# A decoder layer on one core: cross-attention in 64-row halves, the router's two weights as one, and a new order of work in each pass

### What is the reference?

```python
x = x + attn(layernorm(x))                # 16 heads of 16
# cross-attention: 4 query heads of 64, one shared key/value head of 64
xn = rmsnorm(layernorm(x), s);  mn = rmsnorm(ctx, s)
q = rope(einsum('BTD,NDH->BTNH', xn, q_w)) * 64 ** -0.5
k, v = rope(mn @ kv_w[0]), mn @ kv_w[1]
p = softmax(where(mask, q @ k.T, -2.38e38))
x = x + einsum('BTNH,NHD->BTD', p @ v, out_w)
# router: 8 experts, the best one alone; exact gelu
h = layernorm(x)
logits = (h @ w_red) @ (wg / norm(wg)).T  # 256 -> 16 -> 8
x = x + expert[argmax(logits)](h) * max(softmax(logits))
```

### Which lines change?

- Queries and keys of cross-attention are laid over all 128 rows: two query heads one above the other, and the keys twice. Each product over 65 rows becomes two over 64 rows, one on each half of the array, each for half of the columns. The key transposes write the keys twice, from a copy of the rotated keys that VectorE writes twice.
- The mask leaves the 65th row. For the maximum it is added by two bfloat16 matmuls (ones times `mask_add`); for the scores it is a bias of the exponential, one value for each context row, made by three matmuls of one column.
- Probabilities times values is turned round: four heads times three context tiles, each with 112 columns of probabilities as weights and 65 columns of values moving. Its result needs no copy and no four transposes.
- The router's two matrices are multiplied once, ahead; each pass does one product with 8 columns in place of two products and a copy.
- Self-attention takes the bank pairs in the other order (V), and each engine's list of steps in a pass is new.

```diff
-        kxT = carve(R, [S])
-        qxT = carve(R, [G * T])
+        kxT = carve(P, [S + KT])
+        qxT = carve(P, [GP * T])
         vx = carve(KP, [KT, R])
-        mask_row = carve(R, [S], U8)
+        mask_rows = carve(P, [S], U8)
+        mask_add = carve(P, [S + KT], BF16)
+        first_row = carve(P, [2], BF16)
...
-        krot = carve(KP, [KT, GD])
+        krot = carve(KP, [KT, 2, GD])
         enc = carve(T, [D])
         encT = carve(P, [KC, T])
-        pvxT = carve(R, [G * T])
-        redT = carve(HD, [T])
...
+        V = [U[1], U[0]]
...
+                pe.wait_ge(Z["act_mask"], b + 1)
                 for t in range(KT):
-                    mm = turn(kxT_ps[:, KP * t:KP * t + KP], krot[:, t, :], KP, GD)
+                    mm = turn(kxT_ps[:, KP * t:KP * t + KP], krot[:, t, :, :].rearrange("p a d -> p (a d)"), KP, P)
+                for t in range(KT):
+                    mm = pe.matmul(kxT_ps[:, S + t:S + t + 1], mask_add[:, KP * t:KP * t + P], first_row[:, 0:1],
+                                   start=True, stop=True)
                 mm.then_inc(Z["pe_kT"], 1)
...
-                    pe.wait_ge(Z["act_xexp"], KT * (b - 1))
+                    pe.wait_ge(Z["act_xexp"], KT * (b - 2) + 2 + c)
...
-                for g in range(G):
-                    mm = turn(qxT_ps[:, g * T:(g + 1) * T], qrot[:, g * GD:(g + 1) * GD], T, GD)
+                for c in range(GP):
+                    mm = turn(qxT_ps[:, c * T:(c + 1) * T], qrot[:, c * P:(c + 1) * P], T, P)
                 mm.then_inc(Z["pe_qT"], 1)
...
-                    pe.wait_ge(Z["act_sexp"], KC * (b + 1) + u + 1)
+                    pe.wait_ge(Z["act_sexp"], KC * (b + 1) + 2 - u)
                 for n in range(2):
-                    g = 2 * u + n
-                    mm = pe.matmul(U[u][0:T, n, 0:S], top(qxT[:, g * T:(g + 1) * T]), top(kxT[:, :]),
-                                   start=True, stop=True)
+                    rows = slice(GD * n, GD * n + GD)
+                    pe.matmul(U[u][0:T, n, 0:S], top(qxT[rows, u * T:(u + 1) * T]), top(kxT[rows, 0:S]),
+                              start=True, stop=False)
+                for n in range(2):
+                    rows = slice(GD * n, GD * n + GD)
+                    mm = pe.matmul(U[u][0:T, n, 0:S], ones[rows, 0:T], mask_add[rows, 0:S], start=False, stop=True)
                 mm.then_inc(Z["pe_xmax"], 1)
...
+            def xs_region(t, n):
+
+                return U[t % 2][0:KP, n, GW * (t // 2):GW * (t // 2) + GW]
+
+            def cross_scores(t):
+                for n in range(2):
+                    rows = slice(GD * n, GD * n + GD)
+                    pe.matmul(xs_region(t, n), kxT[rows, KP * t:KP * t + KP], qxT[rows, :], start=True, stop=False)
+
+            def cross_shift(t):
+                for n in range(2):
+                    mm = pe.matmul(xs_region(t, n), ones[0:T, 0:KP], neg_diagx[:, GW * n:GW * n + GW],
+                                   start=False, stop=True)
+                mm.then_inc(Z["pe_xexp"], 1)
+
             def cross_exp(b):
+                pe.wait_ge(Z["dve_xmax"], 2 * (b + 1))
+                cross_scores(0)
+                cross_scores(1)
                 pe.wait_ge(Z["pool_Dx"], b + 1)
-                for t in range(KT):
-                    dst = U[t // 2][0:KP, t % 2, 0:G * T]
-                    pe.matmul(dst, kxT[:, KP * t:KP * t + KP], qxT[:, :], start=True, stop=False)
-                    mm = pe.matmul(dst, ones[0:T, 0:KP], neg_diagx, start=False, stop=True)
-                    mm.then_inc(Z["pe_xexp"], 1)
+                cross_shift(0)
+                cross_shift(1)
+
+            def cross_exp_last(b):
+                pe.wait_ge(Z["act_xexp"], KT * b + 1)
+                cross_scores(2)
+                cross_shift(2)
...
-                for t in range(KT):
-                    mm = pe.matmul(pvxT_ps, vx[:, t, :], probx[:, t, :], start=(t == 0), stop=(t == KT - 1))
+                for g in range(G):
+                    at = GW * (g % 2) + T * (g // 2)
+                    for t in range(KT):
+                        mm = pe.matmul(pvx_ps[:, g, :], probx[:, t, at:at + T], vx[:, t, :],
+                                       start=(t == 0), stop=(t == KT - 1))
                 mm.then_inc(Z["pe_xpv"], 1)
-
-            def pvx_turn(b):
-                pe.wait_ge(Z["act_pvx"], b + 1)
-                for g in range(G):
-                    mm = turn(pvx_ps[:, g, :], pvxT[:, g * T:(g + 1) * T], R, T)
-                mm.then_inc(Z["pe_pvx"], 1)
...
-            def router_red(b):
+            def router_logits(b):
                 pe.wait_ge(Z["act_x3T"], b + 1)
                 for c in range(KC):
-                    mm = pe.matmul(redT_ps, wred[:, c, :], xn3T[:, c, :], start=(c == 0), stop=(c == KC - 1))
-                mm.then_inc(Z["pe_red"], 1)
-
-            def router_logits(b):
-                pe.wait_ge(Z["act_red"], b + 1)
-                pe.matmul(logit_ps, redT[:, :], wgT[:, :], start=True, stop=True).then_inc(Z["pe_logit"], 1)
+                    mm = pe.matmul(logit_ps, xn3T[:, c, :], wlog[:, c, :], start=(c == 0), stop=(c == KC - 1))
+                mm.then_inc(Z["pe_logit"], 1)
...
             def iteration(i, N_on=True, S_on=True, C_on=True, L_on=True, R_on=True, Q_on=True):
-
-
                 N, S, C, L, R, Q = i + 2, i + 1, i, i - 1, i - 2, i - 3
-                if C_on:
-                    self_pv(C, 0)
                 if L_on:
                     cross_max(L, 1, C_on)
+                if C_on:
+                    self_pv(C, 0)
+                if C_on:
+                    self_pv(C, 1)
                 if Q_on:
                     router_count(Q)
-                if C_on:
-                    self_pv(C, 1)
                 if S_on:
                     qk(S)
                 if C_on:
...
                 if C_on:
                     kv(C)
                 if L_on:
-                    cross_pv(L, C_on)
+                    cross_exp_last(L)
+                if S_on:
+                    self_max(S, 0)
                 if C_on:
                     x2_turn(C)
-                if S_on:
-                    self_max(S, 0)
-                if C_on:
-                    q_proj(C)
                 if S_on:
                     self_max(S, 1)
                 if L_on:
-                    pvx_turn(L)
-                if C_on:
-                    k_turn(C)
-                if S_on:
-                    v(S)
-                if C_on:
-                    q_turn(C)
+                    cross_pv(L, C_on)
+                if S_on:
+                    self_scores(S)
+                if S_on:
+                    self_shift(S, 0)
+                if C_on:
+                    q_proj(C)
                 if L_on:
                     enc_turn(L)
+                if C_on:
+                    k_turn(C)
+                if S_on:
+                    self_shift(S, 1)
+                if L_on:
+                    out_proj(L)
+                if C_on:
+                    q_turn(C)
                 if R_on:
                     x3_turn(R, C_on)
                 if S_on:
-                    self_scores(S)
-                    self_shift(S, 0)
-                if L_on:
-                    out_proj(L)
-                if R_on:
-                    router_red(R)
-                if S_on:
-                    self_shift(S, 1)
+                    v(S)
                 if R_on:
                     router_logits(R)
-                if C_on:
-                    cross_max(C, 0, S_on)
                 if N_on:
                     x_turn(N)
+                if C_on:
+                    cross_max(C, 0, S_on)
...
+            for c in range(KC):
+                mm = pe.matmul(wlog_ps[:, c, :], wredT[:, c, :], wgT[:, :], start=True, stop=True)
+            mm.then_inc(Z["wlog_pe"], 1)
+            pe.wait_ge(Z["wlog_dve"], 1)
...
+            def cross_exp(b, tiles):
                 act.wait_ge(Z["pe_xpv"], b)
-                for t in range(KT):
+                act.wait_ge(Z["act_kxT"], b + 1)
+                for t in tiles:
                     act.wait_ge(Z["pe_xexp"], KT * b + t + 1)
-                    act.activation(probx[:, t, :], U[t // 2][0:KP, t % 2, 0:G * T], ACT.Exp,
-                                   scale=GD ** -0.5).then_inc(Z["act_xexp"], 1)
-
-            def red_copy(b):
-                act.wait_ge(Z["pe_red"], b + 1)
-                act.wait_ge(Z["pe_logit"], b)
-                copy(redT[:], redT_ps).then_inc(Z["act_red"], 1)
-
-            def pvx_copy(b):
-                act.wait_ge(Z["pe_xpv"], b + 1)
-                act.wait_ge(Z["pe_pvx"], b)
-                copy(pvxT[:], pvxT_ps).then_inc(Z["act_pvx"], 1)
...
+            def mask_op(b):
                 act.wait_ge(Z["ld_mask"], 16 * (b + 1))
-                act.activation(kxT[GD:R, :], mask_row[GD:R, :], ACT.Copy, bias=-BIG, scale=BIG)\
+                act.wait_ge(Z["pe_xmax"], 2 * b)
```

(167 more changed lines are left out.)

35 lines of the change are left out of this document (17 added, 18 removed).

### What does the profiler show before the change?

One profiled execution on the slowest core, in us unless ns is written; L12 is line 12 of the kernel. 1 busy time (PEld: TensorE's weight loads), 2 busy tenths in 40 slices (PEclk: granted clock), 3 DMA queues, 4 the chain that ended last, 5 costly groups with the idle time before them and its releaser, 6 DMA issues.

```text
span 976.2 us, 23660 instructions
## 1 busy us (share of the span) xinstructions
PE 909.7 (93%) x6575; PEld 670.6 (69%) x6576; DVE 523.0 (54%) x1591; ACT 486.8 (50%) x1381; POOL 327.3 (34%) x495
## 2 busy tenths in 40 slices
PE   3899999999999999999999999997599999999994
PEld 2666666666666666666666666653389999999993
DVE  4567677666766667666776667752322232222221
ACT  2455555555555655556555565542144554455441
POOL 2223333333333333333333333320224434344331
PEclk9999999999999999999999999997599999999998
DMA  4222232222322233221221112423111211111110
GB/s 136 86 83 69 75 109 70 83 67 82 104 67 83 67 89 96 69 81 46 64 57 49 58 47 69 134 69 139 53 56 52 56 49 54 53 45 55 50 49 14
DMA packets 37850, 69.10 MB, mean 71 GB/s; under 512 B 11378, under 2 KB 23137, under 8 KB 37442
## 3 DMA queue, kind: packets, MB, share of 16 engines
q1 hardware_dynamic: 31762, 55.92, 19.9%
q0 software_dynamic: 6064, 12.89, 4.4%
HBM read 57.24 MB, written 12.46 MB: 71 GB/s over the span
## 4 chain that ended last, share of the span: by engine, by line
PE 77%; DVE 7%; issue 4%; ACT 3%; POOL 0%; DMA 0%; DVEq 0%; ACTq 0%; SPq 0%; POOLq 0%
PE pair L688 13%; PE bank L698 12%; PE pair L513 8%; PE bank L541 7%; PE bank L442 6%; PE pair L499 5%; PE bank L411 4%; PE bank L455 3%; DVE arena L1003 3%; PE bank L526 3%; PE pair L505 3%; PE bank L559 3%; PE bank L402 2%; PE pair L489 2%; PE pair L514 2%
## 5 line engine op out<-in xcount | busy, mean ns | idle before, releaser
L731 ACT ACTIVATE arena<-bank 128x224 f32<-128x224 f32 (+7 forms) x387 | 147.0, 405 | 210.1 <-PE bank L402 96.7
L688 PEld LDWEIGHTS pair<-arena 128*128 128x128 f32 x1120 | 130.4, 192 | 4.5 <-ACT arena L731 2.8
L1304 POOL TENSOR_SCALAR_AFFINE_SELECT mem<-arena 112x896 bf16<-112x896 f32 x64 | 64.7, 1010 | 204.6 <-DVE arena L1003 181.1
L688 PE MATMUL pair<-arena 128*128 128x128 f32 x1120 | 130.9, 275 | 2.3 <-ACT arena L731 2.3
L698 PE MATMUL bank<-mem,arena 128*128 x560 | 126.8, 380 | 1.5 <-ACT arena L911 1.5
L698 PEld LDWEIGHTS bank<-mem,arena 128*128 128x128 f32 x560 | 103.8, 190 | 14.4 <-issue 1.9
L402 PE MATMUL bank<-ident,arena 112*128 112x112 f32 (+4 forms) x736 | 97.8, 260 | 15.7 <-DVE arena L944 11.8
L911 ACT ACTIVATE arena<-pair,arena 128x128 f32<-128x128 f32 x280 | 76.0, 382 | 59.6 <-PE bank L698 57.9
L402 PEld LDWEIGHTS bank<-ident,arena 112*128 112x128 f32 (+4 forms) x736 | 75.6, 131 | 41.4 <-issue 33.2
L513 PE MATMUL pair<-arena 65*125 65x448 f32 x192 | 90.8, 554 | 3.4 <-POOL neg_diagx L1313 3.4
L1214 DVE COPY arena<-mem 128x1024 f32 x35 | 24.3, 694 | 114.0 <-PE pair L688 113.0
(11 more groups left out here) (132 smaller groups left out, 1468.3 us busy)
## 6 DMA issues: line engine op xcount, KB each, us to landing
arena<-in_ctx SPq DMA_DIRECT2D x32, 375.0 KB
ctxT<-in_ctxT SPq DMA_DIRECT2D x32, 375.0 KB, 3.2
mem<-in_w SPq DMA_DIRECT2D x20, 512.0 KB, 6.5
mem<-in_w SPq DMA_DIRECT2D x2, 3072.0 KB, 12.6
mem<-in_x SPq DMA_DIRECT2D x32, 112.0 KB, 5.8
x_rows<-arena SPq DMA_DIRECT2D x32, 112.0 KB, 2.3
x_rows<-mem SPq DMA_DIRECT2D x32, 112.0 KB, 3.5
arena<-in_b SPq DMA_DIRECT2D x1, 1024.0 KB, 5.0
```

Source lines behind the costliest of these rows:

```text
L688: mm = pe.matmul(hT_ps[odd][:, k, :], w1_now[:, c, P * k:P * k + P], xsT[:, c, :], start=(c == 0), stop=(c == KC - 1))
L731: return act.activation(dst, src, ACT.Copy)
L1304: pool.affine_select(neg_diag[:, HC * c:HC * c + HC, :], nm[:, HC * c:HC * c + HC].unsqueeze(2).to_broadcast([T, HC, T]), [[0, HC], [1, T] ...
```

### What were the times without the change?

| | before |
|---|---|
| time, median of 3 (lowest to highest) | 981.03 us (979.18 to 984.46) |
| the profiled execution: time, span | 977.9 us, 976.2 us |
| granted TensorE clock, mean of the span | 0.976 |
| PE busy | 909.7 us (93%) |
| DVE, ACT, POOL busy | 523.0 (54%), 486.8 (50%), 327.3 us (34%) |
| chain that ended last | PE 77%, DVE 7%, issue 4%, ACT 3% |
| one pass in mid-loop (start of the L499 group at 319.25 us to the next at 339.46 us) | 20.21 us |

### Did it help?

New time over old: 0.9409, so faster.

The changed kernel takes 922.36 us (median of 4 runs, 920.49 to 923.7) beside 980.11 us for the kernel before on the same chip: a ratio of 0.9409, 95% interval 0.9387 to 0.9432, some 58 us less. The profiled execution took 920.49 us, with a span of 918.7 us and a mean granted clock of 0.975 (0.976 before). In mid-loop, 300 to 500 us, the granted clock is 1.00 in both kernels, so the clock has no part in it.

The account below looks back on a forecast made before the run. The prediction took TensorE to bound the loop: savings of about 1.85 us a pass less a 0.3 us new wait, some 1.6 us net over 32 passes, 50 to 55 us. It forecast 926 us, range 898 to 955 us.

Parts of the forecast that it names:

- nearly every microsecond of matmul that goes should shorten the pass: Whole loop: TensorE bounds the 20.21 us pass, only wait of note 0.24 us, so removed matmul time shortens it.
- the new wait of 0.3 us at the second layer norm's turn: Second layer norm's turn: follows self-attention's output after about 3.3 us of matmuls, not over 6; costs 0.3 us a pass.
- Cross scores: Cross-attention scores: each of three tiles falls from 0.92 to about 0.5 us, saving about 1.0 us a pass.
- Value product: Cross-attention probabilities times values: 24 records at 0.09 us, 2.2 us against 2.42 us, saving 0.2 us; 0.9 if loads hide better.
- Router, transposes, mask: TensorE work per pass: router saves 0.4 us, six fewer transposes save 0.25 and 0.2 us, mask matmuls cost about 0.2 us.
- The slower way: VectorE, ScalarE and GpSimd hand results over late, 2.2 us of waits a pass, about 990 us; slower had chance 0.06.

### Why was the prediction right?

**The main cause.** The time fell by 58 us because a pass of the loop fell from 20.21 to 18.30 us, and that took two things at once: less work for TensorE, and an order of steps in which its work alone sets the pass. With all new products in the old order the kernel took 992.3 us, and with the new order and all old products 988.4 us; both are slower than before. The new order together with the router's single product took 953.1 us, 28 us below before. Cross-attention's changes on top (64-row halves, the mask's new place, the turned value product) took it to 922.4 us, another 31 us. What makes the new products cheap is that two 64-row matmuls run side by side: with the products of scores and maxima all on one row half the changed kernel took 976.3 us.

**The forecast of 926 us** with a range of 898 to 955 us held: 922.36 us. That it came so close is luck, since two errors cancel. It said that the products save about 1.85 us a pass and a new wait gives 0.3 us back. In the trace the changed groups save 1.10 us, no wait came, and the groups whose instructions did not change, with the old wait, take 0.81 us less. The order of steps, without which the products give nothing, had no gain in the sum. The net of 1.55 us in each of 32 passes would be 50 us, or 931 us; the forecast took the upper end.

**Step that failed: "nearly every microsecond of matmul that goes should shorten the pass".** It read a nearly full TensorE with one wait of 0.24 us as proof that TensorE sets the pass. With the router's single product alone, 0.45 us of matmul a pass gone, the kernel took 986.45 us: TensorE then waited 0.4 us a pass for VectorE's pick of the expert, and the cross scores for GpSimd's diagonal. The loop that set this pass is scores and output projection on TensorE, VectorE's residual, layer norm and pick, TensorE from the count of tokens to the turn of the second layer norm, ScalarE's copy, the query projection, three VectorE steps ending in self-attention's second maximum, and scores again. Before the change TensorE's own list was hardly longer: the pick was ready only 0.2 us and the diagonal only 0.3 us before TensorE came to them, and the second maximum was 0.24 us late in each pass. Moving the second maximum ahead of query rotation and attention output, with their turns behind the scores, and taking no instruction away, brought that kernel from 986.45 to 972.2 us. The Trainium skill, "Perfetto Trace Analysis", section "Identifying the Most-Contended Engine", warns that the share of matmul busy time is not a good measure of how close TensorE is to its roofline. This trace agrees: TensorE was busy 196.69 of 200 us before the change, and still the groups whose instructions did not change took 0.57 us a pass less in the new order.

**Step that failed: the new wait of 0.3 us at the second layer norm's turn.** It was argued that this turn now follows the self-attention's output after 3.3 us of matmuls and would be late. In the kernel after, these matmuls take 3.72 us (323.85 to 327.57 us), and the first self-attention maximum, put ahead of the turn, 0.35 us more. VectorE has the turn's input ready at 327.60 us; the turn starts at 327.92 us, and no idle time stands before it. So the matmuls were taken too short, and the engines' steps between hardly exceed them. The order was a gain, not a cost: without it the changed kernel took 70 us more.

**Cross scores: mechanism right, size off.** Each tile was forecast at about 0.5 us and takes (0.95 + 0.58) / 3 = 0.51 us. But the old tile was taken at its busy time of 0.92 us, which holds a tail that overlaps the next group; start to start it took 0.76 us. The scores thus save 0.74 us and not 1.0. The small matmuls that add minus the maximum, now twice as many and half as wide, cost 0.2 us more and had no term in the sum.

**Value product: the sign was wrong.** A saving of 0.2 us was forecast at 0.09 us for each record; the 24 records take 2.51 us, 0.105 us each, where the old product took 2.26 us from start to start (its 2.42 us of busy time, too, hold a tail). With its four transposes (0.28 us) gone the turned form is still ahead: with the old product put back the changed kernel took 927.46 us.

**Router, transposes, mask: right in TensorE's time.** Forecast 0.4, 0.45 and -0.2 us, measured 0.45, 0.49 and -0.12 us (0.08 for the one-column matmuls, 0.04 for the maxima). Whether 0.45 us of router work counts depends on the order: taking it away made the kernel 7 us slower in the old order and 35 us faster in the new one.

**The slower way** that was named, late results in several places of a pass with 2.2 us of waits, did not occur in the changed kernel. With the old products in the new order it did in part: a pass of 20.42 us, with 0.47 us of it in one wait ahead of the router.

### What carries over to other kernels?

In a software-pipelined loop, a TensorE that is 98% busy may still run beside a loop of equal length through other engines. Before shrinking its work, follow the chain over one whole pass until it returns to the same instruction; a small wait that stands in every pass, 0.24 us here, is a hint of such a loop, and so is a result that is ready only 0.2 us before it is needed. Work that lies outside the loop gave nothing here until the order was changed. Take a group's cost from start to start, not from its busy time, when groups overlap.

### What did the runs show of the hardware?

Weights of float32 load by columns, not rows. Groups by line and form of the kernel after, 300 to 500 us (count, busy us, mean ns of one):
```profile
L577 PEld LDWEIGHTS bank<-arena,probx 125*112 125x112 f32 x264 | 26.8, 178 | 0.7
...
L418 PEld LDWEIGHTS bank<-arena,ctxT 128*125 128x125 f32 x132 | 15.3, 188 | 0.0
...
L530 PEld LDWEIGHTS pair<-arena 64*125 64x125 f32 x132 | 10.7, 183 | 3.3 <-issue 1.9
```
64 rows of 125 columns take 183 ns, 128 rows of 125 columns 188 ns, while 125 rows of 65 columns took 138 ns before. The Trainium skill, "TensorE: Matmul & The Clock Gate", section "LDWEIGHTS (loading the stationary operand)", states the same rule, and this trace agrees. The time it gives, the columns divided by 1.2 in ns, would be 93 ns for 112 columns (an estimate from that figure), where one float32 load shows 178 ns here; the measurement decides. These records overlap one another: 264 of them are busy for 26.8 us in all, 0.10 us each. It also bears on the value product: 24 narrow records came at 0.105 us each although only 65 columns move. That the 112-column loads set this spacing fits, but no run changed the loads alone.

It was unexpected that groups with the same instructions differ between orders without any idle time shown: the query projection takes 1.05 us start to start before and 0.86 us after, the self-attention value products 1.04 and 0.90 us. In the old order the query projection starts 0.05 us after the copy of its input ended (335.37 to 335.42 us), and the value products stand in two groups with other matmuls between them; in the new order they stand together. That the pipeline drains at these places is argued, not shown.
